# The selector matmuls of a decoder layer go from 32 rows to the 120 rows of their neighbours, with new orders on all engines

## The chip, the cores and the metric

The kernel runs on all eight NeuronCores of one Trainium2 chip, in two dies of four. Each core works on its own eight of the 64 sequences, with no exchange between them. The metric is the device time of the slowest core in microseconds. A core has TensorE (matmuls into the banks of PSUM; the profile shows the loading of its stationary operand as PEld), VectorE (DVE), ScalarE (ACT), GpSimd (POOL) and SyncE (SP, which only issues transfers here). Each engine works through its own list in order, and they signal each other through semaphores.

## The reference

One pre-norm decoder layer on x of 64 x 128 x 128 (batch, position, model):

```
x = x + attn(layernorm(x))            # 16 heads of 8, rope, alibi slopes, causal softmax, output projection
x = x + xattn(layernorm(x), ctx)      # one head over 120 context rows, masked by lengths, softmax, projection
x = x + moe(layernorm(x))             # 16 experts of width 128, 4 picked from 2 of 4 groups, and 2 shared experts
```

In the first part each head computes

```
scores = q k^T / sqrt(8) + slope * (pos_k - pos_q);  scores = where(causal, -1e9, scores)
attn   = softmax(scores);  out = attn v
```

The softmax subtracts the row's maximum, and the change is about the way that this maximum comes into the scores.

## The kernel before, in words

A core holds eight sequences ("batches" b = 0 to 7), in four quarters of two (the loads and projections) and two chunks of four (context projection, router, experts). The heads of one batch are handled in four units of four heads, 32 units in all.

q and k are each split into three bf16 parts. Six products of parts, the bias by position and the causal mask are stacked along the contraction, so that one bf16 matmul over ROWS = 120 partitions gives a head's whole score: 64 rows of mask and 7 groups of 8. The stacks of a quarter are filled by six transfers from SP (stack(h), L341 to L349), copies of the mask (FL) and one transfer of bias rows. Three stack buffers serve four quarters: stack(3) waits for the eighth T unit.

Each step has a short name and an index, and each engine has a list of them, written out by hand (TENSOR_ORDER, VECTOR_ORDER, SCALAR_ORDER, POOL_ORDER). An engine takes its list strictly in order and waits where a semaphore says so. The steps that matter here:

- A0 and N1: moments and normalisation of a quarter; A1, AQ, AK, AV: its transpose and projections; A3, B3, A4, B4: the splits of q (A) and k (B) into parts, spread over ScalarE, GpSimd and VectorE; MK: the masks of the second attention; XB: x with the output bias added.
- S.i: TensorE computes unit i's scores with queries on the partitions into bank pS (L836), VectorE takes the maxima over the keys (L660). The next S waits for that.
- M.b: for a batch, GpSimd doubles its 16 columns of maxima to 32 (L441), TensorE transposes them (L849), ScalarE writes the negated maxima as bf16 (L512) and VectorE the rest (L670). nm then holds, on 32 partitions, two bf16 parts of minus the maximum for each of 16 heads, for 128 queries.
- T.i: the scores once more, transposed (keys on the partitions), into bank pT (L865), with the maximum already subtracted; ScalarE takes the exponential into PT (L523). The next T waits for that.
- V.i: PT times v, with a column of ones for the sums (L879); U.b: ScalarE copies the result of a batch.
- C1 to C7, N2, P2, C6, XW, N3: per batch the normalisation of the attention, output projection, second layer norm, the second attention and the third layer norm. Each is a small matmul or transpose with a small copy behind it.
- W.0 to W.5: the expert weights in two parts (ScalarE L475, GpSimd L446). L3, R, K0 to K3: transposes, router and choice of experts for a chunk. E.i and F.i: an expert's gate and up matmuls (six over 512 columns, L949 to L951) and its down matmuls (L962), 18 a chunk; ScalarE scales F's result and GpSimd adds it up.

The maximum comes into T in two ways. For batches 4 to 7 a transfer (MD, L517) writes nm into the bias rows of the stack, and a T unit is four matmuls over 120 rows. For batches 0 to 3 (b < BY_CHOICE) it is a matmul of its own: of_head has a one for the two rows of each head, and for each of the four heads of a unit the selector matmul over 32 rows (L864) writes minus the maximum into the head's 128 columns of pT, and the score matmul over 120 rows (L865) is added to it. of_head is made once on GpSimd (step XK, L414) from the identity.

Of the kernel before, what the change touches and what calls it, by code (L numbers as in the profile page):

```python
# [70 lines left out]
def steps(table):  # L71
# [9 lines left out]
    L3.0 C1.4 S.30 T.21 M.6 R.0 E.0 V.20 T.22 S.31 C2.4 V.21 T.23 E.1 V.22 T.24 V.23 F.0 E.2 F.1 C3.4 T.25 E.3 M.7 C1.5 V.24 V.25 C2.5 T.26 F.2 C3.5
    E.4 T.27 V.26 F.3 T.28 E.5 C4.4 C4.5 V.27 F.4 T.29 E.6 F.5 C5.4 T.30 C5.5 E.7 V.28 F.6 V.29 C6.4 C6.5 E.8 F.7 C7.4 T.31 V.30 E.9 C7.5 F.8 C1.6
    E.10 V.31 F.9 C1.7 E.11 C2.6 C2.7 F.10 C3.6 C3.7 E.12 F.11 E.13 C4.6 C4.7 F.12 C5.6 C5.7 E.14 C6.6 F.13 C6.7 C7.6 C7.7 E.15 F.14 E.16 L3.1 F.15
    E.17 R.1 F.16 E.18 F.17 E.19 E.20 F.18 F.19 E.21 E.22 F.20 F.21 E.23 E.24 F.22 E.25 F.23 F.24 E.26 F.25 E.27 E.28 F.26 F.27 E.29 E.30 F.28 F.29
# [969 lines left out]
```

## Time and profile before

| | before |
|---|---|
| median of 3 runs | 221.72 us (220.93 to 222.76) |
| profiled execution, its time | 220.37 us |
| its slowest core (core 6), span | 218.3 us |
| spans of the eight cores | 213.5 to 218.3 us |
| mean granted TensorE clock, per core | 0.815 to 0.851 of full speed |
| TensorE busy, share of the span | 89% |
| VectorE, ScalarE, GpSimd busy | 62%, 55%, 47% |

Times in the profile are microseconds from the span's start unless marked ns. A matmul's row has a modelled end, so that the starts of neighbours tell more than the durations. The granted clock is TensorE's: 1.00 is 2.4 GHz and 0.50 is 1.2 GHz, the two levels seen here. A group "x4" in a timeline is four instructions of one line in one row. All rows are of core 6, the slowest, unless another core is named.

### The profile page before, as it was taken

How to read it: one execution, taken by the hardware profiler on the slowest of the kernel's cores; microseconds unless marked ns; L12 is line 12 of the kernel's file. 1: busy time of each engine (PE TensorE's matmuls, PEld its weight loads, DVE VectorE, ACT ScalarE, POOL GpSimd, SP SyncE). 2: the span in 40 equal slices, each digit the busy share in tenths (PEclk: the TensorE clock that was granted, in tenths of full speed). 3: DMA queues.
4: the chain of work that ended last, by engine and by line, in shares of the span. 5: the costliest groups of instructions: out<-in, count | busy, mean ns of one | idle time of the engine just before them, and what ended most of it. 6: DMA issues, size and time to landing. Idle time of an engine off the chain costs nothing.

```text
span 218.3 us, 3851 instructions; the slowest of 8 cores (213.5 to 218.3 us)
## 1 busy us (share of the span) xinstructions
PE 194.7 (89%) x1303; PEld 142.4 (65%) x1303; DVE 136.1 (62%) x349; ACT 119.0 (55%) x303; POOL 102.1 (47%) x137
## 2 busy tenths in 40 slices
...
PEclk9988755555555555558999999999999999999998
...
GB/s 123 221 75 120 72 166 233 104 204 3 3 24 27 48 192 76 2 2 2 5 0 0 5 2 3 0 0 2 3 0 0 51 2 0 0 0 3 2 0 50
DMA packets 10731, 9.93 MB, mean 45 GB/s; under 512 B 1792, under 2 KB 10304, under 8 KB 10304
## 3 DMA queue, kind: packets, MB, share of 16 engines
...
q8 instruction: 10, 0.16, 0.3%
...
## 4 chain that ended last, share of the span: by engine, by line
PE 63%; DVE 17%; POOL 5%; issue 4%; ACT 3%; DMA 2%; SPq 1%; POOLq 1%; DVEq 0%
PE pT L865 8%; PE pY L962 7%; PE pT L864 6%; PE pV L879 6%; PE pS L836 5%; PE pX L773 5%; PE pV L962 3%; DVE th L762 3%; DVE xn1T L768 3%; DMA xl<-x_dram 2%; PE pH L949 2%; PE pH L951 2%; PE pH L950 2%; POOL kmask L435 2%; PE pU L951 2%
## 5 line engine op out<-in xcount | busy, mean ns | idle before, releaser
L660 DVE TENSOR_REDUCE mx<-pS 128x4 f32<-128x512 f32 x32 | 22.0, 688 | 26.0 <-PE pS L836 25.8
L470 POOL TENSOR_TENSOR xw<-qr,xw 128x512 f32<-128x512 f32 x18 | 23.1, 1285 | 28.8 <-ACT qr L579 14.4
L523 ACT ACTIVATE PT<-pT 128x512 f32<-128x512 f32 x32 | 19.1, 598 | 30.5 <-PE pT L865 29.7
L470 POOL TENSOR_TENSOR xw<-kr,xw 128x512 f32<-128x512 f32 x18 | 23.2, 1288 | 14.8 <-ACT kr L579 13.8
L962 PE MATMUL pY<-w_d,xn1T 128*128 128x128 f32 x216 | 29.1, 278 | 0.0
L962 PEld LDWEIGHTS pY<-w_d,xn1T 128*128 128x128 f32 x216 | 27.1, 191 | 2.4 <-issue 1.4
L762 DVE SCALAR_TENSOR_TENSOR th<-th,pH 128x512 f32<-128x512 f32 x27 | 18.5, 684 | 14.2 <-ACT th L563 13.9
L865 PE MATMUL pT<-stacks 120*128 120x128 bf16 x128 | 25.4, 262 | 0.0
L836 PE MATMUL pS<-stacks 120*128 120x128 bf16 x128 | 18.8, 297 | 2.0 <-DVE mx L660 1.8
L579 ACT ACTIVATE qr<-pY,comb 128x128 f32<-128x128 f32 x56 | 15.9, 370 | 6.3 <-PE pY L962 6.3
L768 DVE SCALAR_TENSOR_TENSOR xn1T<-th,pU 128x512 f32<-128x512 f32 x27 | 18.5, 687 | 1.0
L563 ACT ACTIVATE th<-pH 128x512 f32<-128x512 f32 x27 | 16.4, 608 | 4.9 <-PE pH L951 4.5
L864 PE MATMUL pT<-nm,of_head 32*128 32x128 bf16 x64 | 18.1, 282 | 0.3 <-ACT PT L523 0.3
L879 PE MATMUL pV<-PT,Vs 128*9 128x128 f32 x256 | 16.2, 347 | 2.0 <-DVE nm L670 1.3
L865 PEld LDWEIGHTS pT<-stacks 120*128 120x128 bf16 x128 | 11.7, 107 | 8.9 <-issue 1.1
L836 PEld LDWEIGHTS pS<-stacks 120*128 120x128 bf16 x128 | 13.1, 133 | 6.0 <-DVE mx L660 3.1
L397 POOL TENSOR_TENSOR rstd<-mv,mhalf 128x1 f32<-128x1 f32 (+1 forms) x20 | 12.5, 623 | 5.0 <-DVE mv L603 3.4
L441 POOL COPY mx<-mx 128x16 f32<-128x16 f32 x8 | 2.0, 256 | 24.3 <-DVE mx L660 24.3
L395 POOL TENSOR_SCALAR mv<-mv 128x1 f32<-128x1 f32 (+1 forms) x19 | 5.0, 265 | 17.8 <-DVE mv L600 17.7
L579 ACT ACTIVATE kr<-pY,comb 128x128 f32<-128x128 f32 x36 | 10.3, 378 | 5.3 <-PE pY L962 3.8
L949 PE MATMUL pH<-x3h,gate_l 128*128 128x512 f32 x27 | 12.5, 462 | 0.5 <-DVE th L762 0.4
L864 PEld LDWEIGHTS pT<-nm,of_head 32*128 32x128 bf16 x64 | 6.3, 98 | 10.1 <-issue 3.3
...
## 6 DMA issues: line engine op xcount, KB each, us to landing
...
```

What stands on the lines that cost most here:

```text
L470: pool.tensor_tensor(so_far, yw[i % 2], so_far, ALU.add).then_inc(s.acc_ok, 1)
L523: act.activation(PT[:, i % 2, :], pT[:, :], ACT.Exp).then_inc(s.p_ok, 1)
L579: last = act.activation(yw[i % 2][:, q, :], bank[:, q * SEQ:(q + 1) * SEQ], ACT.Copy, scale=comb[:, m, q, e:e + 1])
L660: dve.reduce_max(mx[:, b % 2, u * HU:(u + 1) * HU], pS[:, :].rearrange("p (j k) -> p j k", j=HU), AX.X).then_inc(s.mx_ok, 1)
L762: dve.scalar_tensor_tensor(act_a[:, i % 2, :], th[:, i % 2, :], 1.0, H_BANK[SECOND[i]][:, :], ALU.add, ALU.mult).then_inc(s.a_ok, 1)
L768: dve.scalar_tensor_tensor(gb[:, i % 2, :], act_a[:, i % 2, :], 0.5, U_BANK[SECOND[i]][:, :], ALU.mult, ALU.mult).then_inc(s.g_ok, 1)
L836: last = pe.matmul(pS[:, j * SEQ:(j + 1) * SEQ], Qs[b // QB][0:ROWS, h, seq], Ks[b // QB][0:ROWS, h, seq], start=True, stop=True)
L864: pe.matmul(cols, of_head[:, h:h + 1].broadcast_to([2 * HEADS, SEQ]), nm[:, b % 2, :], start=True, stop=False)
L865: last = pe.matmul(cols, Ks[b // QB][0:ROWS, h, seq], Qs[b // QB][0:ROWS, h, seq], start=b >= BY_CHOICE, stop=True)
L879: last = pe.matmul(pV[j * TILE:j * TILE + VC, u * SEQ:(u + 1) * SEQ], Vs[:, b // NB, b % NB, u * HU + j, :], PT[:, i % 2, j * SEQ:(j + 1) ...
L949: pe.matmul(bank, lo[:, e, :], x3h[:, m], start=True, stop=False)
L962: last = pe.matmul(Y_BANK[SECOND[i]][:, q * SEQ:(q + 1) * SEQ], gb[:, i % 2, q * SEQ:(q + 1) * SEQ], w_d[:, e, :], start=True, stop=True)
```

## The change

nm and of_head get 128 partitions instead of 32. Both are cleared once on GpSimd, and only their first 32 partitions are written afterwards. The selector matmul reads 120 rows of each instead of 32: 88 rows of zeros are added to its sum. So all matmuls of S and T are over 120 rows and give 128 rows of output. Two clearings are added to step MS, with the counts that wait for them (XK on GpSimd, the first M on VectorE, K0), and the transfers and the writes of nm name their 32 rows. The number of matmuls is unchanged.

The four lists of steps are laid out anew. The steps are the same; their order on each engine differs. All that the prediction speaks of can be read from the lists.

```diff
 TENSOR_ORDER = steps("""
-    A1.0 AK.0 AQ.0 A1.1 AV.0 A1.2 AK.1 AQ.1 AV.1 AK.2 VW.0 AQ.2 A1.3 VW.1 S.0 S.1 AK.3 S.2 S.3 AQ.3 S.4 M.0 AV.2 S.5 T.0 S.6 T.1 S.7 V.0 T.2 S.8 V.1
-    M.1 T.3 V.2 S.9 T.4 S.10 V.3 T.5 S.11 V.4 C1.0 T.6 S.12 V.5 M.2 C2.0 T.7 S.13 C3.0 V.6 V.7 S.14 T.8 C1.1 S.15 T.9 C2.1 V.8 S.16 C4.0 C3.1 T.10
...
+    A1.0 AQ.0 AK.0 A1.1 AV.0 AK.1 AQ.1 A1.2 AK.2 VW.0 AV.1 AQ.2 VW.1 S.0 A1.3 S.1 S.2 AQ.3 S.3 AK.3 S.4 M.0 AV.2 S.5 T.0 S.6 T.1 V.0 S.7 T.2 V.1 S.8
+    M.1 T.3 V.2 S.9 V.3 T.4 S.10 C1.0 T.5 S.11 V.4 T.6 S.12 M.2 C2.0 V.5 T.7 S.13 C3.0 V.6 V.7 S.14 T.8 C1.1 S.15 T.9 V.8 C2.1 S.16 C4.0 T.10 C3.1 V.9
+    M.3 S.17 T.11 V.10 C5.0 S.18 T.12 V.11 S.19 C6.0 C4.1 T.13 S.20 C5.1 C7.0 V.12 T.14 S.21 V.13 C1.2 C6.1 S.22 T.15 C7.1 C2.2 S.23 V.14 V.15 C3.2
+    M.4 C1.3 S.24 AV.3 M.5 C2.3 S.25 C4.2 C3.3 S.26 C5.2 S.27 T.16 C4.3 T.17 C5.3 C6.2 S.28 V.16 C7.2 C6.3 T.18 V.17 C7.3 V.18 S.29 T.19 S.30 V.19
+    L3.0 C1.4 S.31 T.20 M.6 R.0 T.21 C2.4 E.0 V.20 T.22 C3.4 T.23 V.21 E.1 F.0 V.22 V.23 T.24 E.2 T.25 M.7 C1.5 F.1 T.26 E.3 C2.5 V.24 F.2 C3.5 E.4
...
 VECTOR_ORDER = steps("""
-    A0.0 A0.1 N1.0 FL.2 N1.1 A0.2 AK.0 AQ.0 A3.0 N1.2 FL.3 A0.3 AK.1 A4.0 FL.6 AQ.1 AK.2 FL.7 N1.3 AQ.2 A3.1 FL.10 S.0 A4.1 S.1 A3.2 S.2 S.3 FL.11 S.4
...
+    A0.0 A0.1 N1.0 FL.2 N1.1 FL.3 AQ.0 AK.0 A0.2 A3.0 A0.3 N1.2 AK.1 A4.0 N1.3 A3.1 AQ.1 AK.2 FL.6 FL.7 FL.10 AQ.2 S.0 A4.1 S.1 S.2 S.3 S.4 M.0 A3.2
...
 SCALAR_ORDER = steps("""
-    FL.0 A1.0 A1.1 B3.0 A3.0 B4.0 AV.0 A4.0 FL.1 A1.2 FL.4 A3.1 VW.0 B3.1 AV.1 A4.1 FL.5 B4.1 A1.3 A3.2 B3.2 FL.8 FL.9 VW.1 M.0 B4.2 A4.2 T.0 T.1 T.2
-    M.1 B3.3 T.3 T.4 U.0 T.5 W.0 T.6 M.2 C2.0 T.7 U.1 A3.3 T.8 W.1 C2.1 T.9 C4.0 W.2 T.10 B4.3 M.3 P2.0 T.11 A4.3 C4.1 C6.0 T.12 U.2 P2.1 T.13 W.3
-    C6.1 T.14 W.4 T.15 W.5 U.3 AV.2 M.4 C2.2 MD.4 C2.3 M.5 AV.3 C4.2 MD.5 T.16 C4.3 P2.2 T.17 C6.2 P2.3 C6.3 T.18 T.19 U.4 T.20 L3.0 T.21 M.6 R.0 MD.6
...
+    FL.0 A1.0 A1.1 A3.0 B3.0 A4.0 AV.0 B4.0 FL.1 A1.2 B3.1 FL.4 FL.5 VW.0 AV.1 A3.1 B4.1 VW.1 A3.2 A4.1 A1.3 FL.8 FL.9 B3.2 M.0 A4.2 T.0 T.1 A3.3 T.2
+    M.1 B4.2 T.3 U.0 T.4 T.5 T.6 C2.0 B3.3 M.2 T.7 AV.2 U.1 A4.3 T.8 T.9 C2.1 W.0 T.10 M.3 B4.3 C4.0 T.11 P2.0 T.12 U.2 C4.1 C6.0 T.13 W.1 P2.1 T.14
+    C6.1 T.15 C2.2 U.3 M.4 MD.4 W.2 C2.3 M.5 W.3 W.4 C4.2 W.5 T.16 C4.3 P2.2 T.17 C6.2 P2.3 AV.3 C6.3 T.18 MD.5 T.19 U.4 L3.0 T.20 M.6 R.0 T.21 E.0
...
 POOL_ORDER = steps("""
-    MS.0 A0.0 A0.1 A0.2 A3.0 MK.0 MK.1 MK.2 A4.0 XK.0 MK.3 A0.3 A3.1 XB.0 A4.1 M.0 A3.2 XB.1 MK.4 M.1 XB.2 XB.3 A4.2 M.2 MK.5 W.0 XW.0 N2.0 M.3 A3.3
-    N2.1 W.1 A4.3 XW.1 C6.0 C6.1 W.2 M.4 N3.0 N3.1 W.3 M.5 N2.2 N2.3 W.4 XW.2 C6.2 C6.3 XW.3 N3.2 N3.3 W.5 M.6 F.0 MK.6 M.7 XW.4 F.1 N2.4 N2.5 F.2
...
+    MS.0 A0.0 A0.1 A3.0 A0.2 A0.3 A4.0 XK.0 A3.1 MK.0 MK.1 XB.0 XB.1 A4.1 A3.2 M.0 M.1 A3.3 XB.2 A4.2 M.2 MK.2 N2.0 M.3 MK.3 MK.4 N2.1 XW.0 XW.1 W.0
+    C6.0 A4.3 C6.1 N3.0 M.4 W.1 N3.1 M.5 N2.2 W.2 N2.3 XW.2 W.3 C6.2 C6.3 M.6 XW.3 N3.2 N3.3 W.4 W.5 M.7 F.0 F.1 XB.3 F.2 N2.4 N2.5 F.3 F.4 XW.4 MK.5
...
-        nm = sb("nm", [2 * HEADS, 2, SEQ], BF16)
-        of_head = sb("of_head", [2 * HEADS, HEADS], BF16)
+        nm = sb("nm", [128, 2, SEQ], BF16)
+        of_head = sb("of_head", [128, HEADS], BF16)
...
                     pool.memset(choice[:, :, :], SENTINEL).then_inc(s.cleared, 1)
+                    pool.memset(nm[:, :, :], 0.0).then_inc(s.cleared, 1)
+                    pool.memset(of_head[:, :], 0.0).then_inc(s.cleared, 1)
                 if step == "XK":
                     pool.wait_ge(s.qa_in, 16)
-                    pool.tensor_tensor(of_head[:, :], idf[0:2 * HEADS, 0:HEADS], idf[0:2 * HEADS, HEADS:2 * HEADS], ALU.add).then_inc(s.of_head_ok, 1)
+                    pool.wait_ge(s.cleared, 7)
+                    pool.tensor_tensor(of_head[0:2 * HEADS, :], idf[0:2 * HEADS, 0:HEADS], idf[0:2 * HEADS, HEADS:2 * HEADS], ALU.add).then_inc(s.of_head_ok, 1)
...
                     dve.wait_ge(s.nm_hi, i + 1)
+                    if i == 0:
+                        dve.wait_ge(s.cleared, 7)
...
-                            pe.matmul(cols, of_head[:, h:h + 1].broadcast_to([2 * HEADS, SEQ]), nm[:, b % 2, :], start=True, stop=False)
+                            pe.matmul(cols, of_head[0:ROWS, h:h + 1].broadcast_to([ROWS, SEQ]), nm[0:ROWS, b % 2, :], start=True, stop=False)
```

## Rows read from the trace of the kernel before

**Rows 1.** The page: busy time of each engine, and the granted clock in 40 slices.
```profile
PE 194.7 (89%) x1303; PEld 142.4 (65%) x1303; DVE 136.1 (62%) x349; ACT 119.0 (55%) x303; POOL 102.1 (47%) x137
PEclk9988755555555555558999999999999999999998
```

**Rows 2.** Busy us by stretch: from:to, length, engines, granted clock, DMA share, GB/s.
```profile
33.50:84.00 50.50, 50.24 (x334) 26.13 (x334) 20.65 (x50) 18.54 (x40) 15.06 (x25) 0.50 0.30 94
```

**Rows 3.** Timeline of TensorE, one unit: start us, us, engine, line, operation.
```profile
60.89 0.63 PE L836 MATMUL pS<-stacks 120*128 120x128 bf16 x4
61.46 0.28 PE L864 MATMUL pT<-nm,of_head 32*128 32x128 bf16 x1
61.68 0.29 PE L865 MATMUL pT<-stacks 120*128 120x128 bf16 x1
61.90 0.28 PE L864 MATMUL pT<-nm,of_head 32*128 32x128 bf16 x1
...
63.06 0.42 PE L773 MATMUL pX<-q_sb,at 128*128 128x128 f32 x1
```

**Rows 4.** Timeline of TensorE behind the stage, at half clock, batch 4.
```profile
93.17 0.61 PE L836 MATMUL pS<-stacks 120*128 120x128 bf16 x4
93.57 0.63 PE L865 MATMUL pT<-stacks 120*128 120x128 bf16 x4
93.99 0.73 PE L907 MATMUL pX<-ctxs,xn2T 128*128 128x120 f32 x2
```

**Rows 5.** Timeline of TensorE on core 0, the first T unit, at full clock.
```profile
30.29 0.23 PE L864 MATMUL pT<-nm,of_head 32*128 32x128 bf16 x1
30.45 0.23 PE L865 MATMUL pT<-stacks 120*128 120x128 bf16 x1
```

**Rows 6.** Timeline of TensorE, at full clock.
```profile
105.26 0.39 PE L836 MATMUL pS<-stacks 120*128 120x128 bf16 x4
105.48 0.39 PE L865 MATMUL pT<-stacks 120*128 120x128 bf16 x4
```

**Rows 7.** Core 0, by line: durations in ns, first and last start in us.
```profile
L864 PE MATMUL pT<-nm,of_head x64: 224/282/283, 30.3 to 79.4; 32*128 32x128 bf16 x64
...
L949 PE MATMUL pH<-x3h,gate_l x27: 389/476/504, 102.2 to 200.5; 128*128 128x512 f32 x27
```

**Rows 8.** Busy us by stretch on core 0, columns as in rows 2.
```profile
34.00:79.00 45.00, 45.00 (x306) 23.19 (x298) 19.13 (x48) 17.66 (x39) 14.68 (x23) 0.50 0.32 93
...
85.00:88.00 3.00, 1.98 (x14) 1.31 (x13) 2.47 (x10) 0.81 (x3) 1.12 (x4) 1.00 0.01 3
```

**Rows 9.** Timeline of ScalarE, two Exps at full clock.
```profile
101.47 0.60 ACT L523 ACTIVATE PT<-pT 128x512 f32<-128x512 f32 x1 [1.10 <-PE pT L865]
...
103.09 0.59 ACT L523 ACTIVATE PT<-pT 128x512 f32<-128x512 f32 x1
```

**Rows 10.** Timeline of GpSimd at the start.
```profile
0.72 0.20 POOL L385 MEMSET ones_r<- 128x128 f32 x1 [0.29 <-POOLq L1048]
...
5.50 0.71 POOL L397 TENSOR_TENSOR rstd<-mv,mhalf 128x2 f32<-128x2 f32 x1 [3.40 <-DVE mv L603]
...
13.92 0.66 POOL L431 CAST len_f<-len_i 128x8 f32<-128x8 int32 x1
...
18.24 0.67 POOL L420 TENSOR_TENSOR split<-qr,split 128x256 bf16<-128x256 f32 x1
```

**Rows 11.** GpSimd's share of W.3 to W.5, by line.
```profile
L446 POOL TENSOR_TENSOR up_l<-up_raw,up_h x3: 1807/1808/1811, 84.3 to 102.4; 128x768 fp32r<-128x768 f32 x3
```

**Rows 12.** Busy us behind the stage, columns as in rows 2.
```profile
85.00:100.00 15.00, 13.56 (x90) 9.79 (x86) 10.35 (x29) 6.00 (x19) 6.71 (x12) 0.50 0.00 1
```

**Rows 13.** Timeline of TensorE, an E step's first matmul and the F behind it.
```profile
113.73 0.48 PE L949 MATMUL pH<-x3h,gate_l 128*128 128x512 f32 x1
...
115.20 1.05 PE L962 MATMUL pY<-w_d,xn1T 128*128 128x128 f32 x8
```

**Rows 14.** Busy us by stretch on core 5, columns as in rows 2.
```profile
100.00:107.00 7.00, 7.00 (x40) 5.48 (x39) 4.24 (x12) 2.77 (x7) 0.00 (x0) 0.51 0.01 4
```

More of the change, by code:

```diff
@@ L81 @@
[L81 to L84, printed above, removed]
@@ new lines @@
+    M.4 C1.3 S.24 AV.3 M.5 C2.3 S.25 C4.2 C3.3 S.26 C5.2 S.27 T.16 C4.3 T.17 C5.3 C6.2 S.28 V.16 C7.2 C6.3 T.18 V.17 C7.3 V.18 S.29 T.19 S.30 V.19
+    L3.0 C1.4 S.31 T.20 M.6 R.0 T.21 C2.4 E.0 V.20 T.22 C3.4 T.23 V.21 E.1 F.0 V.22 V.23 T.24 E.2 T.25 M.7 C1.5 F.1 T.26 E.3 C2.5 V.24 F.2 C3.5 E.4
+    F.3 V.25 V.26 T.27 E.5 T.28 C4.4 F.4 V.27 C4.5 E.6 F.5 C5.4 T.29 V.28 E.7 T.30 F.6 T.31 V.29 E.8 F.7 V.30 V.31 C5.5 E.9 C6.4 C6.5 F.8 C7.4 C7.5
+    E.10 C1.6 F.9 C1.7 E.11 C2.6 C2.7 F.10 C3.6 C3.7 E.12 F.11 E.13 C4.6 C4.7 F.12 C5.6 C5.7 E.14 C6.6 F.13 C6.7 C7.6 C7.7 E.15 F.14 E.16 L3.1 F.15
@@ L86 @@
+    E.17 R.1 F.16 E.18 F.17 E.19 E.20 F.18 E.21 F.19 F.20 E.22 E.23 F.21 F.22 E.24 E.25 F.23 E.26 F.24 E.27 F.25 E.28 F.26 E.29 F.27 F.28 E.30 E.31
+    F.29 E.32 F.30 E.33 F.31 F.32 E.34 F.33 E.35 F.34 F.35
 """)
 VECTOR_ORDER = steps("""
-    A0.0 A0.1 N1.0 FL.2 N1.1 A0.2 AK.0 AQ.0 A3.0 N1.2 FL.3 A0.3 AK.1 A4.0 FL.6 AQ.1 AK.2 FL.7 N1.3 AQ.2 A3.1 FL.10 S.0 A4.1 S.1 A3.2 S.2 S.3 FL.11 S.4
-    M.0 A4.2 S.5 S.6 S.7 AK.3 S.8 M.1 S.9 S.10 AQ.3 S.11 C1.0 S.12 A3.3 M.2 S.13 C3.0 S.14 C1.1 S.15 N2.0 S.16 C3.1 C5.0 S.17 M.3 N2.1 S.18 C5.1 S.19
@@ new lines @@
+    S.5 AQ.3 S.6 S.7 S.8 A4.2 M.1 S.9 AK.3 S.10 C1.0 S.11 FL.11 S.12 M.2 S.13 C3.0 S.14 C1.1 S.15 N2.0 S.16 A3.3 C3.1 S.17 M.3 C5.0 S.18 N2.1 A4.3
+    S.19 S.20 C5.1 C7.0 S.21 C1.2 S.22 N3.0 C7.1 S.23 C3.2 M.4 C1.3 S.24 N2.2 N3.1 S.25 C3.3 S.26 M.5 C5.2 N2.3 S.27 C5.3 S.28 C7.2 C7.3 S.29 N3.2
+    N3.3 S.30 C1.4 L3.0 S.31 M.6 K0.0 K1.0 E.0 K2.0 E.1 K3.0 E.2 M.7 C1.5 C3.4 E.3 C3.5 E.4 N2.4 N2.5 E.5 E.6 C5.4 E.7 E.8 C5.5 E.9 C7.4 C7.5 E.10
+    C1.6 N3.4 C1.7 N3.5 E.11 C3.6 C3.7 E.12 N2.6 N2.7 E.13 C5.6 C5.7 E.14 C7.6 C7.7 E.15 N3.6 N3.7 E.16 L3.1 E.17 K0.1 K1.1 E.18 K2.1 E.19 E.20 K3.1
@@ L95 @@
+    E.21 E.22 E.23 E.24 E.25 E.26 E.27 E.28 E.29 E.30 E.31 E.32 E.33 E.34 E.35
 """)
 SCALAR_ORDER = steps("""
[L98 to L100 removed]
@@ L105 @@
+    E.16 L3.1 F.15 E.17 R.1 F.16 E.18 E.19 F.17 E.20 E.21 F.18 F.19 E.22 F.20 E.23 F.21 E.24 F.22 E.25 E.26 F.23 F.24 E.27 E.28 F.25 F.26 E.29 F.27
+    F.28 E.30 E.31 E.32 F.29 F.30 E.33 F.31 F.32 E.34 E.35 F.33 F.34 F.35
 """)
 POOL_ORDER = steps("""
-    MS.0 A0.0 A0.1 A0.2 A3.0 MK.0 MK.1 MK.2 A4.0 XK.0 MK.3 A0.3 A3.1 XB.0 A4.1 M.0 A3.2 XB.1 MK.4 M.1 XB.2 XB.3 A4.2 M.2 MK.5 W.0 XW.0 N2.0 M.3 A3.3
-    N2.1 W.1 A4.3 XW.1 C6.0 C6.1 W.2 M.4 N3.0 N3.1 W.3 M.5 N2.2 N2.3 W.4 XW.2 C6.2 C6.3 XW.3 N3.2 N3.3 W.5 M.6 F.0 MK.6 M.7 XW.4 F.1 N2.4 N2.5 F.2
@@ L112 @@
+    F.5 F.6 C6.4 C6.5 XW.5 MK.6 F.7 F.8 N3.4 N3.5 MK.7 N2.6 F.9 N2.7 F.10 F.11 XW.6 C6.6 C6.7 XW.7 F.12 F.13 N3.6 N3.7 F.14 F.15 F.16 F.17 F.18 F.19
+    F.20 F.21 F.22 F.23 F.24 F.25 F.26 F.27 F.28 F.29 F.30 F.31 F.32 F.33 F.34 F.35
 """)
```

21 lines of the change are left out of this document (5 added, 16 removed).

## The prediction

> **What bounds the kernel now.** First the page: TensorE is busy 89% of the span, no other engine over 62%, and the clock row stands at half in 13 of its 40 slices [rows 1]. The profiled execution took 220.37 us and its slowest core spans 218.3; the median of the runs shown, 221.72, is 1.35 above it. Then the same core cut into stages [rows 2]: from the first T step (33.5 us) to the end of the sixteenth (84.0) TensorE is busy 50.24 of 50.50 us, at 1.2 GHz throughout, while VectorE has 20.65 us of work, ScalarE 18.54, GpSimd 15.06. TensorE alone sets the pace there, 50.5 / 16 = 3.16 us for each unit of four heads. In the last third of the page TensorE is full again, at 2.4 GHz: what is saved ahead of the experts moves them forward whole.
>
> Then the timeline of one unit of that stage [rows 3]. The selector matmul (32 rows) and the score matmul (120 rows) alternate and start 0.22 us apart: 1.60 us for eight, from 61.46 to 63.06. Matmuls of one shape go twice as fast at the same clock: four of S in 0.40 us, four of T of the later batches in 0.42 [rows 4], 0.105 each. At 2.4 GHz it is the same picture: core 0 entered the stage at full clock and has 0.16 us from one to the next [rows 5], against 0.22 for four of one shape, 0.055 each [rows 6]. It is the change of rows that costs, not the second write into the same columns: from a score matmul to the next head's selector, which writes other columns, it takes the same 0.22 us (61.68 to 61.90) as into the same columns (61.46 to 61.68) [rows 3].
>
> [...]
>
> **The change, part by part.**
> *The shape.* Sixteen T units (batches 0 to 3) keep their 128 matmuls, now all on 120 rows. At 1.2 GHz eight cost 8 x 0.105 = 0.84 us instead of 1.60: 0.76 less, 12.2 over 16 units. The step from S into T costs 0.57 us now (60.89 to 61.46) and 0.40 without the switch (rows 4): 0.17 more for the units that follow an S, about half of them, 1.4 us. Together 13.6 us of TensorE time; if the clock stays low and nothing else steps in, the stage falls to 36.9 us, 2.3 a unit.
>
> *The clock.* Core 0 has 1.2 GHz from 34 to 79 us, with TensorE busy all 45 of them, and 2.4 GHz from 85 to 88, soon after its last selector matmul at 79.4 [rows 7, 8]. The mixed pairs leave the array idle half of the time, though the row calls it busy; without them I expect 2.4 GHz early in the stage. TensorE's work there is then some 18.4 us, and it is the bound no more. Next is the single pT bank: a T of 2 x 0.22 = 0.44 us (rows 6), 0.17 for the last one to end, 0.60 of Exp, 0.1 of handover: 1.3 us a unit as the floor; VectorE needs 20.65 / 16 = 1.29. The queues are in order and each will sometimes wait for another: at full clock the nearest two Exps of the trace follow each other by 1.62 us [rows 9]. They have only four matmuls in T and little of C1 to C7 between them, so I take 2.0 us a unit, 32 in all: 18.5 saved. The ends: 13.6 with the clock low all the time, and 50.5 - 16 x 1.62 = 24.6 with the rhythm of rows 9.
>
> *The start.* On GpSimd the length copy, the query mask and three key masks stand from 13.92 to 18.24, and only then comes A4.0, for which the first stack transfers wait [rows 10]; a fourth mask stands ahead of A0.3, which holds up N1.3 and so A1.3 and, behind that, S.0 on TensorE. The new orders put A0.3 and A4.0 ahead of all masks and S.0 ahead of A1.3. Against it: A4.0 now stands behind A0.3, which needs x of quarter 3, and VectorE has its fills, AK and AQ before S.0 as ever. Between nothing and those 4.3 us; I take 2.0, the middle, as VectorE is the next in line.
>
> *Memsets, waits, nm.* Two memsets more on GpSimd ahead of A0.0: 0.20 us for one of 128x128, so at most 0.4 for both, in 3.40 us in which GpSimd waits for VectorE [rows 10]; without that cover they would delay the first normalisation by as much. The new waits for the cleared count are over by then; behind them stand XK on GpSimd and M.0 on VectorE, both later than 18 us. The nm transfers keep their 32 rows; MD.5 moves behind T.18, with T.19 and its V still ahead of T.20, which needs it. Nothing charged.
>
> *Stack 3.* SP's list is unchanged; stack(3) is let go by the eighth T unit, now earlier. Of its splits A3.3 and A4.3 move up on ScalarE, but B3.3 goes from T.2 to T.6 and the last on GpSimd, A4.3, behind C6.0, which waits for P2.0 (behind T.11). From there to S.24 (behind T.15) are at least three units, 6 us, for a subtraction and a transfer. Nothing charged; it is in the third case below.
>
> *Between the stage and the experts.* From the last selector matmul to the first E core 0 takes 22.8 us, partly at full clock [rows 7]. Core 6 has half clock there to 100 us and TensorE busy 13.56 of 15 [rows 12], core 0 at full clock 1.98 of 3 [rows 8]: chains of small steps bound it once the clock is up, so full clock throughout is worth little, some 0.5 us. On ScalarE W.3 and W.4 now stand ahead of C4.2, and on GpSimd W.4 and W.5 behind N3.3, 1.81 us each [rows 11], beside the 5 us from N3.3 over L3.0 to the first E. I let the gain and these cancel, 1 us either way.
>
> Sum: 18.5 + 2.0 = 20.5 us off the profiled 220.37, 199.9; with the 1.35 us to the median 201.2, said as **201 us**.
>
> **The rivals.**
> *Half clock stays (30%).* The pairs are mended, but the slowest core sees 1.2 GHz through the stage. For: on core 6 it stayed from 85 to 100 us with TensorE busy 13.56 of 15 and no selector matmul left [rows 12]. Against: core 0. It saves 13.6 and 1.5 of the start: 206.6 us.
> *Another wait takes over (10%).* Exp, reduce, the C chains or stack 3 stall TensorE, say 2.7 us a unit (43.2 in all) with the start unchanged: 7.3 us saved, 214.4. For: ScalarE's idle time ahead of almost every Exp goes, and with it the room for its other steps. Against: no engine but TensorE has over 1.3 us of work a unit.
> *No gain (5%).* Either the weights cannot be loaded ahead on equal rows, or the accumulation costs the 0.22 us; then only the start moves: 219 to 222 us. Rows 4 speak against the first, the equal steps of rows 3 against the second.
> *Slower (5%).* The clock falls among the experts, a dense stretch at 2.4 GHz. An E step takes 1.47 us and an F 1.05 [rows 13], 2.5 together, at 1.2 GHz as much again. Core 5 had half clock from 100 to 107 us with TensorE busy throughout [rows 14], so it exists near their start. Eight or nine of 36 experts at half clock eat the gain; twelve give 201 + 30 = 231. Against: the slowest core holds full clock from the 20th slice to the last but one [rows 1].
> *Forecast (50%).*
>
> **How the numbers follow.** The forecast's own range is 196 (24.6 us saved, nothing at the start) to 205; with the half-clock case, 205 to 208, it holds 80%. Range 195 to 208.5. A measurement here tells 1%, 2.2 us, from no change. Faster by over 1%: forecast, half clock and the third case, 0.90; the rest is 0.05 and 0.05.
>
> **What would show it.** Shape: the T matmuls of batches 0 to 3 start 0.105 us apart at half clock, 0.06 at full. Clock: the tenths row reads 9 instead of 5 from about 40 us. Stage: first to last selector matmul in 30 to 37 us, not 50, TensorE under 90% busy at full clock, and Exp as a releaser ahead of the T matmuls. Start: first S near 22 us. After: last selector to first E in 22 to 24 us, from there to the end 111 us as on core 0 before (102.2 to 213.5). If the pair still takes 0.22 us, the first step is wrong; if it takes 0.12 at full clock and the stage still 45 us, the estimate of the next bound is.

## The result, and the profile after

The changed kernel took 196.75 us as the median of four timed runs (194.4 to 203.73), against 221.81 (220.93 to 222.76) for the kernel before on the same chip: a ratio of 0.878 [0.869, 0.888]. The ratio leaves out executions in which the cores of one die ran longer at a lower granted clock than those of the other, and the profiled ones of the changed kernel (195.85 us) and of one later run (e17) are of that kind. The two that the ratio rests on took 194.4 and 195.15 us; a second profile of the changed kernel, a1, stands beside the first in the table of medians below. Timed again later the changed kernel took 195.62 us, 0.878 [0.872, 0.883]. The forecast said 201, range 195 to 208.5: faster, as it said, but by 26 to 27 us instead of 21, and with 194.8 us, the middle of those two, just under the range.

The slowest core of the profiled execution is core 6 again, with a span of 193.9. Busy times, and the granted clock in 40 slices (here 4.85 us each), as in [rows 1]:

```profile
PE 166.2 (86%) x1303; PEld 131.5 (68%) x1303; DVE 137.1 (71%) x349; ACT 118.2 (61%) x303; POOL 100.0 (52%) x139
...
PEclk9969978999999657579999999999999999999996
```

The work is the same (VectorE 136.1 us before, 137.1 now; ScalarE 119.0 and 118.2), TensorE's records are 28.5 us shorter, and where the row of fives was, only the slices 14 to 18 still stand below 9, some 63 to 87 us, behind the stage. Core 6 cut at the prediction's marks:

| core 6, us | before | after | saved | charged |
|---|---|---|---|---|
| start to first selector matmul | 33.5 | 31.3 | 2.2 | 2.0 |
| first to last selector matmul | 50.2 | 25.5 | 24.7 | 18.5 |
| last selector to first E | 23.4 | 25.3 | -1.9 | 0 |
| first E to the end | 111.2 | 111.8 | -0.6 | 0 |
| span | 218.3 | 193.9 | 24.4 | 20.5 |

The stage itself, in the view of busy times by stretch (length; TensorE, its loads, VectorE, ScalarE, GpSimd; granted clock, DMA share, GB/s), with the two stretches behind it that stand at full clock and the two at half:

```profile
31.30:57.00 25.70, 22.84 (x343) 16.31 (x341) 22.01 (x53) 16.48 (x39) 12.65 (x23) 1.00 0.57 164
57.00:64.40 7.40, 5.37 (x53) 3.45 (x51) 6.45 (x17) 3.59 (x9) 4.38 (x7) 1.00 0.45 150
64.40:74.60 10.20, 7.90 (x59) 5.32 (x60) 6.60 (x17) 5.08 (x14) 6.15 (x11) 0.50 0.01 2
74.60:78.10 3.50, 1.67 (x23) 1.11 (x21) 3.35 (x5) 1.19 (x2) 3.22 (x4) 0.99 0.00 0
78.10:84.90 6.80, 6.80 (x34) 5.72 (x32) 4.41 (x18) 3.53 (x9) 1.33 (x2) 0.50 0.01 2
```

Against [rows 2]: the clock is 1.00 instead of 0.50, TensorE's 50.24 us have become 22.84, and VectorE, with 22.01 of 25.70 us, is nearly as full as TensorE. A unit takes 25.5 / 15 = 1.70 us. The first pairs of the stage, timeline of TensorE:

```profile
31.29 0.23 PE L869 MATMUL pT<-nm,of_head 120*128 120x128 bf16 x1
31.35 0.22 PE L870 MATMUL pT<-stacks 120*128 120x128 bf16 x1
31.41 0.22 PE L869 MATMUL pT<-nm,of_head 120*128 120x128 bf16 x1
31.46 0.22 PE L870 MATMUL pT<-stacks 120*128 120x128 bf16 x1
```

The starts are 0.055 us apart where [rows 5] has 0.16 and [rows 3] 0.22. A unit's eight matmuls begin within 0.4 us.

All later runs were cut in the same way. Medians over the eight cores, us (a1 is the changed kernel again; e11, e13 and e18 have selector matmuls in later batches too, so that these marks do not fit them):

| kernel | first S | first selector | stage | last selector to E | E to end | span |
|---|---|---|---|---|---|---|
| before | 23.7 | 32.05 | 49.5 | 23.1 | 111.3 | 216.5 |
| after | 22.0 | 29.1 | 25.5 | 24.9 | 112.1 | 191.6 |
| a1_changed_again | 21.95 | 29.6 | 25.6 | 24.25 | 111.65 | 191.4 |
| e1_shape_only | 24.2 | 32.95 | 25.8 | 21.4 | 110.8 | 190.95 |
| e2_orders_only | 22.3 | 29.45 | 49.2 | 22.8 | 112.5 | 214.3 |
| e4_rows64 | 21.75 | 28.85 | 49.6 | 22.4 | 112.2 | 212.5 |
| e4b_rows96 | 21.9 | 29.05 | 25.7 | 24.0 | 111.9 | 190.75 |
| e3b_grouped32 | 22.15 | 28.85 | 25.9 | 24.1 | 111.7 | 190.85 |
| e5b_double_selector | 21.95 | 28.7 | 27.4 | 23.3 | 112.0 | 192.15 |
| e6b_more_reduce | 22.4 | 31.05 | 28.3 | 24.1 | 111.9 | 195.75 |
| e10_hybrid | 22.15 | 29.0 | 29.4 | 21.3 | 110.8 | 190.15 |
| e12_hybrid2 | 21.95 | 28.5 | 25.6 | 23.8 | 111.6 | 190.15 |
| e14_no_low | 22.1 | 29.65 | 24.1 | 22.6 | 111.5 | 188.3 |
| e15_filler | 22.7 | 29.75 | 25.8 | 21.3 | 111.3 | 188.9 |
| e16_filler_start | 22.05 | 28.85 | 26.2 | 21.4 | 111.5 | 188.6 |
| e17_hybrid2_filler | 22.65 | 29.65 | 26.6 | 24.1 | 112.3 | 192.2 |

### The profile page after: what moved, and what is told of

Its sections match the earlier page's. It is cut to its first block, busy times and chain, and to the rows that moved or that the text cites. A ratio compares the mean times of both kernels' runs of the same rounds, so it can differ in the third digit from the quotient of the medians.

```text
span 193.6 us, 3854 instructions; the slowest of 8 cores (189.3 to 193.9 us)
## 1 busy us (share of the span) xinstructions
PE 165.1 (85%) x1303; PEld 130.4 (67%) x1303; DVE 137.3 (71%) x349; ACT 118.3 (61%) x303; POOL 99.8 (52%) x139
## 4 chain that ended last, share of the span: by engine, by line
PE 49%; DVE 19%; DMA 9%; POOL 6%; issue 5%; ACT 5%; SPq 2%; POOLq 1%; ACTq 1%; DVEq 0%
PE pY L967 9%; DMA stacks<-split 6%; PE pV L884 4%; POOL xw L473 3%; PE pX L778 3%; DMA xl<-x_dram 3%; PE pT L870 3%; PE pV L967 3%; PE pS L841 3%; PE pH L954 3%; DVE mx L663 2%; DVE xn L611 2%; DVE x L611 2%; PE pU L956 2%; PE pH L956 2%
## 5 line engine op out<-in xcount | busy, mean ns | idle before, releaser
L473 POOL TENSOR_TENSOR xw<-qr,xw 128x512 f32<-128x512 f32 x18 | 23.0, 1277 | 24.6 <-ACT qr L584 16.8
L473 POOL TENSOR_TENSOR xw<-kr,xw 128x512 f32<-128x512 f32 x18 | 23.1, 1284 | 20.6 <-ACT kr L582 20.2
L767 DVE SCALAR_TENSOR_TENSOR th<-th,pH 128x512 f32<-128x512 f32 x27 | 18.4, 683 | 16.7 <-ACT th L566 16.6
L773 DVE SCALAR_TENSOR_TENSOR xn1T<-th,pU 128x512 f32<-128x512 f32 x27 | 18.5, 687 | 1.9 <-PE pY L967 1.1
L841 PE MATMUL pS<-stacks 120*128 120x128 bf16 x128 | 13.5, 232 | 4.5 <-DVE mx L663 3.4
L870 PE MATMUL pT<-stacks 120*128 120x128 bf16 x128 | 16.4, 235 | 0.4 <-ACT PT L526 0.4
L841 PEld LDWEIGHTS pS<-stacks 120*128 120x128 bf16 x128 | 8.7, 104 | 9.5 <-DVE mx L663 7.0
L954 PE MATMUL pH<-x3h,gate_l 128*128 128x512 f32 x27 | 13.3, 492 | 0.1
L582 ACT ACTIVATE kr<-pV,comb 128x128 f32<-128x128 f32 x36 | 10.3, 371 | 4.9 <-DVE comb L762 2.5
L884 PE MATMUL pV<-PT,Vs 128*9 128x128 f32 x256 | 12.8, 289 | 0.0
L486 ACT ACTIVATE stacks<-mask_sb 64x2048 bf16<-64x2048 bf16 x6 | 11.2, 1898 | 2.2 <-DMA mask_sb<-mask_rows_dram 2.2
L954 PE MATMUL pU<-x3h,up_l 128*128 128x512 f32 x27 | 10.9, 404 | 0.0
L956 PE MATMUL pU<-x3h,up_h 128*128 128x512 f32 x27 | 10.9, 403 | 0.0
```

Source lines behind the costliest of these rows:

```text
L473: pool.tensor_tensor(so_far, yw[i % 2], so_far, ALU.add).then_inc(s.acc_ok, 1)
L582: last = act.activation(yw[i % 2][:, q, :], bank[:, q * SEQ:(q + 1) * SEQ], ACT.Copy, scale=comb[:, m, q, e:e + 1])
L767: dve.scalar_tensor_tensor(act_a[:, i % 2, :], th[:, i % 2, :], 1.0, H_BANK[SECOND[i]][:, :], ALU.add, ALU.mult).then_inc(s.a_ok, 1)
L773: dve.scalar_tensor_tensor(gb[:, i % 2, :], act_a[:, i % 2, :], 0.5, U_BANK[SECOND[i]][:, :], ALU.mult, ALU.mult).then_inc(s.g_ok, 1)
L841: last = pe.matmul(pS[:, j * SEQ:(j + 1) * SEQ], Qs[b // QB][0:ROWS, h, seq], Ks[b // QB][0:ROWS, h, seq], start=True, stop=True)
L870: last = pe.matmul(cols, Ks[b // QB][0:ROWS, h, seq], Qs[b // QB][0:ROWS, h, seq], start=b >= BY_CHOICE, stop=True)
```

## The experiments

Every diff is against the changed kernel.

### Which half of the change does it: e1_shape_only, e2_orders_only

```diff
 # e1: the four lists of steps are those of the kernel before; 120 rows kept
 # e2: the new lists kept; nm, of_head and the selector matmul as before:
-pe.matmul(cols, of_head[0:ROWS, h:h + 1].broadcast_to([ROWS, SEQ]), nm[0:ROWS, b % 2, :], start=True, stop=False)
+pe.matmul(cols, of_head[:, h:h + 1].broadcast_to([2 * HEADS, SEQ]), nm[:, b % 2, :], start=True, stop=False)
```

> The 120-row selector with the old orders on all engines. Theory (the shape carries the gain, the orders a little at the start): T matmuls of batches 0 to 3 start 0.055 us apart at full clock, the stage from first to last selector takes 26 to 29 us instead of 50, the first selector stays at 30 to 33 us; time 197 to 201 us. Rival (the new orders are needed to use the faster T): the shape alone leaves 35 us or more in the stage, time 206 us or more.

> The new orders with the old 32-row selector. Theory: only the start moves, by 2 us; the stage stays at 49 to 51 us at half clock; time 218 to 221 us. Rival (the orders carry a good part): under 215 us.

e1 took 194.9 us, 0.879 [0.876, 0.883]; e2 took 218.06, 0.980 [0.972, 0.989]. The shape alone gives all that the whole change gives, and e1 came out 2 us under what was expected of it. The table shows why the orders add nothing to it: beside e1 they bring the first selector matmul forward by 3.85 us and give back 3.5 between the stage and the first E, and 1.3 behind it (by a1: 3.35, 2.85 and 0.85). With 32 rows, where that later stretch does not get longer, they are worth 2%. e2's stage on core 0 is that of [rows 2] again (length; TensorE, loads, VectorE, ScalarE, GpSimd; clock, DMA share, GB/s):

```profile
30.70:80.70 50.00, 49.53 (x339) 26.46 (x337) 22.20 (x54) 17.09 (x39) 14.06 (x23) 0.53 0.30 95
```

VectorE has the same 22 us to do as in the changed kernel, but in twice the time, and waits for TensorE: 19.8 us in 13 waits for bank pS alone.

### How many rows: e4_rows64, e4b_rows96

```diff
-pe.matmul(cols, of_head[0:ROWS, h:h + 1].broadcast_to([ROWS, SEQ]), nm[0:ROWS, b % 2, :], start=True, stop=False)
+pe.matmul(cols, of_head[0:64, h:h + 1].broadcast_to([64, SEQ]), nm[0:64, b % 2, :], start=True, stop=False)   # e4b: 96
```

> As the changed kernel, but the selector matmul reads 64 rows (32 of them zeros) instead of 120, in alternation with the 120-row score matmuls. [...]

> The selector matmul reads 96 rows, the score matmul 120, in alternation. [...]

Two outcomes stood against each other. If 64 rows cost as much as 32, e4 would take 217 to 220 us, if they cost nothing, 194 to 197. If 96 cost nothing, e4b would take 194 to 198 us, if any number other than the neighbour's 120 costs, 216 to 220.

e4 took 217.4 us, 0.978 [0.970, 0.986], no better than 32 rows with the same lists (e2); e4b took 194.69 in a single run, as 120 rows. All 64 selector matmuls of core 0 in each (duration min/median/max in ns, first and last start), e4 and then e4b:

```profile
L869 PE MATMUL pT<-nm,of_head x64: 226/286/286, 28.3 to 77.9; 64*128 64x128 bf16 x64
```

```profile
L869 PE MATMUL pT<-nm,of_head x64: 219/219/232, 28.0 to 53.8; 96*128 96x128 bf16 x64
```

The first pairs of the stage, timeline of TensorE on core 0 at full clock, again e4 and then e4b:

```profile
28.26 0.23 PE L869 MATMUL pT<-nm,of_head 64*128 64x128 bf16 x1
28.42 0.23 PE L870 MATMUL pT<-stacks 120*128 120x128 bf16 x1
28.58 0.23 PE L869 MATMUL pT<-nm,of_head 64*128 64x128 bf16 x1
```

```profile
28.03 0.23 PE L869 MATMUL pT<-nm,of_head 96*128 96x128 bf16 x1
28.09 0.22 PE L870 MATMUL pT<-stacks 120*128 120x128 bf16 x1
28.15 0.22 PE L869 MATMUL pT<-nm,of_head 96*128 96x128 bf16 x1
```

64 rows beside 120 start 0.16 us apart, as 32 do [rows 5], and the stage is 49.6 us; 96 beside 120 start 0.06 apart, against the 0.055 of 120 beside 120, and the stage is 25.7 us. So unequal rows do not cost by being unequal: of the three numbers tried beside 120, 32 and 64 cost the same and 96 next to nothing. Where between 64 and 96 that changes, and why, no run shows.

### The change of rows, or the adding up: e3b_grouped32

The selector matmuls keep 32 rows, but a unit's four come first and its four score matmuls behind them, so that the rows change twice a unit and not eight times, while all that is added up stays.

```diff
+if b < BY_CHOICE:
+    for j in range(HU):
+        pe.matmul(pT[:, j * SEQ:(j + 1) * SEQ], of_head[0:32, ...], nm[0:32, b % 2, :], start=j == 0, stop=False)
 for j in range(HU): ...
-        pe.matmul(cols, of_head[0:ROWS, ...], nm[0:ROWS, b % 2, :], start=True, stop=False)
-        last = pe.matmul(cols, ..., start=b >= BY_CHOICE, stop=True)
+        last = pe.matmul(cols, ..., start=b >= BY_CHOICE, stop=b >= BY_CHOICE or j == HU - 1)
```

> As the changed kernel, but the selector keeps 32 rows and a T unit issues its four selector matmuls first and its four score matmuls after them. Theory (a change of rows costs, not 32 rows as such): two changes a unit instead of eight, full clock in most of the stage, time 194 to 199 us. Rival A (a 32-row matmul is slow in itself): each selector at least 0.1 us from the next at full clock. Rival B (the clock falls because of 32-row matmuls, in whatever order they stand): half clock in the stage, 8 x 0.105 us and two changes a unit, stage of 37 us or more, 205 us or more.

196.0 us, 0.883 [0.871, 0.894]. Timeline of TensorE on core 0, one unit between an S and the projections behind it:

```profile
40.94 0.40 PE L841 MATMUL pS<-stacks 120*128 120x128 bf16 x4
41.27 0.39 PE L867 MATMUL pT<-nm,of_head 32*128 32x128 bf16 x4
41.59 0.40 PE L871 MATMUL pT<-stacks 120*128 120x128 bf16 x4
41.82 0.61 PE L778 MATMUL pX<-q_sb,Uc 128*128 128x128 f32 x4
```

Groups of one shape follow each other after 0.33, 0.32 and 0.23 us: four matmuls are 0.22 (the last), a change of rows adds 0.1. The second write into the same columns is there all the same, so the rival of the accumulation has fallen. The clock is 1.00 through the stage on this core, and the stage 25.9 us in the median. What cost the time was alternating, not the 32 rows.

### What bounds the stage now: e5b_double_selector, e6b_more_reduce

```diff
+pe.matmul(cols, of_head[0:ROWS, ...], nm[0:ROWS, b % 2, :], start=False, stop=False)      # e5b: a second selector per head
+dve.reduce_max(spare[:, 2 * i:2 * i + 2], pS[:, 0:2 * SEQ]..., AX.X)                       # e6b: behind each of the first 16 S
```

> As the changed kernel, but every selector matmul is issued twice, the second time added up (the maximum is subtracted twice, which the division by the sum takes out again): 64 matmuls more, 3.5 us of TensorE time at full clock in the stage. Theory (VectorE sets the pace of the stage, 22.01 of 25.7 us busy): most of it is hidden, stage under 1.5 us longer, time 194 to 197 us. Rival (TensorE is still the bound): the whole 3.5 us comes, 198 to 200 us.

> As the changed kernel, but for batches 0 to 3 VectorE first takes the maxima of two of the four heads of each unit into a tile that nobody reads: 16 reductions of 128x256 more, some 0.35 to 0.4 us each, 6 us of VectorE time. Theory (VectorE sets the pace of the stage): the stage grows by 4 to 6 us, time 199 to 202 us. Rival (the loop over pT and Exp, or TensorE, sets it): under 2 us.

e5b: 196.94 us, 0.889 [0.880, 0.897]. Its 64 matmuls more are 64 x 0.055 = 3.5 us of TensorE; the stage grew by 1.9. e6b: 200.04 us, 0.901 [0.896, 0.907]. Of its 16 reductions of 0.42 us, five stand ahead of the first selector, which came 1.95 later; the other eleven are 4.6 us of VectorE in the stage, which grew by 2.8. Both times lie in the expected ranges, but neither stage grew as either side expected (under 1.5 or the whole 3.5; 4 to 6 or under 2). The stretches of the stage on core 0, e5b and then e6b (columns as above):

```profile
28.40:55.70 27.30, 26.13 (x406) 19.74 (x404) 22.58 (x53) 16.93 (x39) 12.56 (x23) 1.00 0.65 171
```

```profile
31.50:60.00 28.50, 22.71 (x343) 16.29 (x341) 25.40 (x64) 16.60 (x39) 12.72 (x23) 1.00 0.50 145
```

Each addition costs 54 to 61% of itself: TensorE and VectorE carry the stage together, handing bank pS to and fro. The waits of both in the changed kernel's stage say the same (core 6, 31.3 to 57 us; us in total, times, longest), first TensorE's, then VectorE's:

```profile
PE pS L841 <- DVE mx L663: 1.3, 4, 0.4
PE pX L778 <- DVE xn L611: 1.2, 1, 1.2
PE pX L854 <- POOL mx L444: 0.3, 1, 0.3
```

```profile
DVE mx L663 <- PE pS L841: 1.9, 4, 0.6
DVE nm L675 <- ACT high L515: 0.7, 1, 0.7
DVE rsum L680 <- PE pX L778: 0.5, 2, 0.2
DVE sm L702 <- PE pX L912: 0.2, 1, 0.2
```

Each waits for the other in four places, and none of these waits of TensorE is for Exp.

### Can the early start and the short way to the experts be had together: e10 to e13

e10 takes the new lists up to T.12 and the old ones from there; e12 switches at the end of the 16 units. e11 and e13 are the same with the selector for six batches.

```diff
-BY_CHOICE = 4
+BY_CHOICE = 6      # e11 and e13 only
```

> The 120-row selector with the new orders up to about the thirteenth T unit and the old ones from there on. Theory (the new orders win 2 to 3 us at the start and lose 2 to 3 between the stage and the experts, where W.3 and W.4 stand ahead of C4.2 on ScalarE; both parts are independent): first selector at 28 to 31 us as in the changed kernel, from the last selector to the first E 22 to 23 us as with the old orders, time 191.5 to 193.5 us. Rival (the start's gain is given back whatever the later order, by the clock or by stack 3): 194 to 196 us, as each order alone.

> As the kernel before it in this list, and six batches instead of four take their maximum by the selector matmul, so that two of the four small transfers of nm go, and their waits. Eight units get four matmuls more, 0.23 us each at full clock, 1.8 us, in a stretch where TensorE waits for others. Theory: no longer than the hybrid, perhaps 0.5 to 1 us shorter, as the chain from M.4 to the first T of batch 4 loses a transfer; 191 to 193 us. Rival (TensorE's time there is on the path): 1 to 2 us longer than the hybrid.

> The 120-row selector, the new orders to the end of the sixteenth T unit, the old ones behind it, and ScalarE's W.2 to W.5 spread out (W.2 ahead of T.15, W.3 behind it, W.4 and W.5 behind C4.2). Theory (the first hybrid lost 3.9 us of its stage because the old order has C4.1 straight behind T.12, and TensorE waited 6.5 us there; start, stage and the part behind are otherwise independent): stage 25.5 to 26 us, from the last selector to the first E 21 to 23 us, rest 111 us, time 190 to 193 us. Rival (what the start wins is lost behind it in every order): 194 to 196 us.

> As the kernel before it in this list, with six batches instead of four on the selector matmul: two small transfers and their waits less, 32 matmuls of 120 rows more. In the first hybrid the same step gave nothing or 1.5 us. Theory: 0 to 1.5 us shorter than the kernel before it. Rival (TensorE's time there is on the path): 1 to 2 us longer.

196.91 us, 0.887 [0.881, 0.894]; 195.23, 0.880 [0.873, 0.886]; 194.87, 0.877 [0.872, 0.881]; 195.6, 0.879 [0.874, 0.884]. None can be told from the changed kernel as faster, so the gains of the two orders did not add up as the theory had it. e12 keeps the stage (25.6), but its way to the first E is 23.8, not the 21 to 23 expected. e10 has the short way (21.3 and 110.8) but a stage of 29.4: at the seam TensorE, between T.12 and T.13, waits for a transpose whose input VectorE normalises beside one of GpSimd's subtractions (core 0):

```profile
50.75 0.33 PE L778 MATMUL pX<-q_sb,xn 128*128 128x128 f32 x1 [1.50 <-DVE xn L611]
```

That wait is less than half of the 3.9 us by which the stage is longer than in the changed kernel. Behind it this core also has half clock for 6.8 us of the stage (busy times by stretch, columns as above):

```profile
52.10:58.90 6.80, 5.83 (x51) 4.11 (x49) 3.24 (x9) 3.19 (x7) 6.13 (x8) 0.50 0.41 127
```

### VectorE beside GpSimd's subtractions: e14_no_low

Timeline of the changed kernel on core 6, behind the stage:

```profile
66.30 1.98 DVE L611 TENSOR_SCALAR xn<-x,mv,rstd 128x128 f32<-128x128 f32 x1
66.39 1.80 POOL L449 TENSOR_TENSOR up_l<-up_raw,up_h 128x768 fp32r<-128x768 f32 x1
...
68.33 0.47 PE L778 MATMUL pX<-q_sb,xn 128*128 128x128 f32 x1 [1.43 <-DVE xn L611]
```

The same instruction took 0.34 us at 62.13 with GpSimd at rest. Here it ends at 68.28, just behind the subtraction (68.19), and TensorE waits 1.43 us for it. VectorE's record starts 0.09 us ahead of GpSimd's and is 1.64 us longer than the short one, beside an instruction of 1.80. By what the one holds up the other, the trace does not show. In e14 the subtraction becomes a clearing of the same tile:

```diff
-pool.tensor_tensor(lo[:, third(i), :], raw[:, third(i), :], hi[:, third(i), :].bitcast(F32), ALU.subtract)
+pool.memset(lo[:, third(i), :].bitcast(F32), 0.0)
```

> As the changed kernel, but GpSimd clears the low parts of the expert weights instead of subtracting for them (so the correction that they bring is left out): the six operations of 1.81 us, which read two operands, become clearings of about 1 us that read none. Theory (a normalisation on VectorE, 0.33 us by itself, takes 1.5 to 2.3 us while one of these subtractions runs, and the chains behind the stage wait for it): every such row falls to about 0.33 us, and 2 to 4 us go between the last selector and the first E; time 191 to 194 us. Rival (the long rows are waits that something else would fill): under 1 us.

192.49 us, 0.865 [0.859, 0.872]. GpSimd's instruction takes 0.74 us instead of 1.81 (timeline of e14, core 6):

```profile
61.45 0.74 POOL L449 MEMSET up_l<- 128x768 f32 x1
```

The stage is 1.4 us shorter, the way to the first E 2.3 (1.65 by a1). One part of the expectation failed: the normalisation beside this clearing still takes 0.77 us, not 0.33 (and the expectation's 2.3 us beside a subtraction is a row of two, 2.29 on core 6 of e1; single ones reach 1.98), and ends 0.08 us behind it (61.50 to 62.27), although the clearing reads nothing, and two beside the last two clearings take 1.68 together. What was won is that GpSimd's instruction is shorter. This bounds what the subtractions cost where they stand; it is not a version of the kernel.

### The half clock behind the stage: e15_filler, e16_filler_start

What TensorE waits for there in the changed kernel (core 6, 57 to 82 us; us in total, times, longest) is mostly one small step after another:

```profile
PE pX L778 <- DVE xn L611: 1.4, 1, 1.4
PE pY L778 <- DVE x L611: 1.3, 1, 1.3
PE pX L912 <- ACT xn2T L478: 1.1, 1, 1.1
PE pS L841 <- DVE mx L663: 0.8, 2, 0.6
```

The second of them is again a normalisation beside a subtraction; for the third, ScalarE has the weight copies W.3 and W.4 ahead of it (1.56 us from 63.50).

e15 puts 16 matmuls that nothing reads, each over 512 columns of ones, between TensorE's steps from C1.3 to S.28; e16 adds 14 more among the projections at the start.

```diff
-    M.4 C1.3 S.24 AV.3 M.5 C2.3 S.25 C4.2 ...
+    M.4 C1.3 X.0 S.24 X.1 AV.3 M.5 X.2 C2.3 X.3 S.25 X.4 C4.2 ...
+if step == "X": pe.matmul(pU[:, :]..., ones_r[:, :], ones_r[:, :]..., start=True, stop=True)
```

> As the changed kernel, with 16 matmuls of 128x512 on a tile of ones into a bank that is free then, spread over TensorE's list from C1.3 to S.28, 0.22 us each at full clock, 3.5 us together. Theory (the clock falls to half behind the stage because TensorE idles in the chains there, and that costs little, since the chains bound that part): the clock stays at or near full to the first E, and the time stays within 1 us of the changed kernel. Rival A (the fall of the clock costs 2 to 3 us there): 192 to 193.5 us. Rival B (fillers only lie in the way): 1 to 3 us longer, with the clock falling as before.

> The changed kernel with the 16 fillers behind the stage and 14 more at the start, from AV.0 to S.4, into the bank that V uses later. Theory (three of eight cores fall to half clock ahead of the stage and start it at 31 us instead of 28 to 29; a busier TensorE keeps them up): all cores start the stage at 28 to 29.5 us, slowest core 1 to 2 us shorter than with the 16 alone, 190 to 192 us. Rival (the start is bound by transfers and VectorE, and fillers lie in the way): no gain or 1 us more.

e15: 192.55 us, 0.866 [0.860, 0.872]. Core 6 by stretches:

```profile
57.00:64.00 7.00, 6.50 (x76) 4.89 (x74) 5.96 (x18) 2.80 (x7) 3.88 (x8) 0.98 0.49 155
64.00:75.00 11.00, 9.46 (x97) 6.10 (x94) 7.76 (x22) 7.30 (x20) 8.70 (x14) 1.00 0.01 3
75.00:82.00 7.00, 5.40 (x50) 4.21 (x50) 6.08 (x19) 4.12 (x11) 3.05 (x3) 1.00 0.00 0
```

and the clock in 40 slices of the slowest core of e15:

```profile
PEclk9969978999969999999999999999999999999996
```

Where the changed kernel has half clock from 64.4 to 74.6 and from 78.1 to 84.9, full clock stands, and the way to the first E falls from 24.9 us (24.25 in a1) to 21.3, although TensorE has 16 matmuls more to do. The time is that of rival A (the fall of the clock costs 2 to 3 us there), not that of the theory. e16 took 192.85 us (192.54 to 193.49 in six runs), 0.871 [0.868, 0.874], against 0.878 [0.872, 0.883] for the changed kernel in the same comparison. Its eight cores do reach the first selector evenly, at 28.6 to 29.7 us, where e15's are spread from 28.4 to 31.7, but the time is no shorter for it, not the 190 to 192 us expected. Its median and e15's are the lowest of all complete versions; e15's interval, [0.860, 0.872], ends where a1's begins and overlaps that of the first measurement, e16's overlaps both, so that the gain of some 2 us is likely rather than certain.

### Everything together, and the changed kernel again: e17, e18, a1

e17 is e12 with 16 fillers as in e15, e18 is e13 with 30 as in e16, a1 the changed kernel unaltered.

> The second hybrid of orders with the 16 fillers. Theory (the longer part behind the stage comes from the clock, not from the new order): same as fillers on the changed kernel, 191.5 to 193 us. Rival (orders and clock both count and add up): 190 to 191.5 us.

> The second hybrid, six batches on the selector matmul, fillers at the start and behind the stage. If what each gave adds up: 189 to 191 us; if they win the same time: 191 to 193 us.

> The changed kernel as it is, beside the three that follow, since comparisons of different calls stand on different runs of the kernel before: 194 to 196 us.

194.59 us, 0.876 [0.870, 0.882]; 194.88, 0.878 [0.873, 0.883]; 195.62, 0.878 [0.872, 0.883]. e17 and e18 missed both of their expected ranges; only a1 came as expected. With the old orders behind the stage the fillers bring nothing that can be told: in e17 the granted clock between the last selector and the first E is 0.89 to 0.94 on the eight cores (0.72 to 0.78 in the changed kernel), and that way is still 24.1 us. The traces show a part of what holds it: on core 3 of e17 four of the six normalisations in that stretch are long (1.27, 1.27, 1.84 and 1.81 us), on core 2 of e15 two (1.26 and 1.82). Whether that is all was not tried.

## Why the prediction was right or wrong

The time came out just under the range, because one term of the sum was too small by 6.2 us; the mechanism was right in its first two steps.

- **The shape.** Right in mechanism and price. It said 0.105 us apart at half clock, 0.06 at full; the pairs stand 0.055 apart at full clock. The change of rows was the cost (e3b, e4, e4b), not the second write. The rival "No gain", 219 to 222 us, has fallen in both its forms: on equal rows, with a weight load of its own for each matmul (341 loads for 343 matmuls in the stage, core 6) and with the second write into the same columns, it is 0.055 us from start to start.
- **The clock.** Right: 1.00 from the first pair on, on all eight cores (in a1 one core of the eight has 0.94). The traces give the clock as a share of full speed; the prediction's 2.4 and 1.2 GHz are names for 1.00 and 0.50. That the mixed pairs leave the array idle was the author's estimate, from 0.22 us against 0.105; what the runs show is the clock with and without them. e2 is the counterpart: with 32 rows core 0 has TensorE busy 49.53 of 50.00 us of the stage and a clock of 0.53. The rival that kept half clock (30%) has fallen; it leant on core 6 after the stage, where the clock does fall (0.50 from 85 to 100 us, [rows 12]) and still does (0.50 from 64.4 to 74.6).
- **The step that failed: "I take 2.0 us a unit, 32 in all: 18.5 saved".** It measured 1.70, a stage of 25.5 us and 24.7 saved. This is the term of the sum that was mis-sized, by 6.2 us. (In the floor of 1.3 us beside it the 0.1 of handover stands in no row of the prediction; core 0 of e4 has 0.04 us from the end of a T to Exp and 0.05 from Exp to the next T, 29.61 to 30.30 us.) The value was raised above the rhythm of [rows 9] because the first batches carry more work in a unit; but in those 1.62 us VectorE already was busy for 1.49 (core 6, 101.47 to 103.09), and 1.70 is 5% from them. That they came so near is partly luck: they are one pair of Exps, and not the nearest, as the text has it. In the same trace, at full clock, two stand 1.09 us apart:

```profile
109.41 0.60 ACT L523 ACTIVATE PT<-pT 128x512 f32<-128x512 f32 x1 [0.76 <-PE pT L865]
110.50 0.60 ACT L523 ACTIVATE PT<-pT 128x512 f32<-128x512 f32 x1 [0.49 <-PE pT L865]
```

It also named the wrong neighbour. Exp was to be seen as a releaser ahead of the T matmuls, and ends none of TensorE's waits in the stage; the maxima do, 1.3 us ahead of S in four waits. And TensorE was to be "the bound no more", with 18.4 us of work; its records cover 22.84 of 25.70 us, and both it and VectorE pay more than half for what is added to them (e5b, e6b).

- **The range.** Its low end took that term at its best, 24.6, and at the same time "nothing at the start". The two have nothing to do with each other, and both came out on the good side. It also leaves out the 1.35 us to the median: 220.37 - 24.6 + 1.35 is 197.1, not 196. With the start's own middle, 2.0, the low end would have been 220.37 - 24.6 - 2.0 + 1.35 = 195.1, with its full 4.3 us 192.8.
- **The start.** The 2.0 charged measured 2.2 on core 6 and 2.95 in the median of the cores (2.45 in a1); first S at 22.0 in the median, as said ("near 22"). e1 shows it to be the orders' work: without them the first selector stands at 32.95.
- **Between the stage and the experts.** Charged 0 with 1 either way; it cost 1.9 on core 6 and 1.8 in the median (1.15 in a1), 24.9 us where 22 to 24 was said. Two prices in it were too low. "Full clock throughout is worth some 0.5 us": the fillers took 3.6 off (2.95 by a1). And of the weight splits only their own 1.81 us were counted, not what VectorE does beside them: between the last selector and the first E, GpSimd has 15.3 us of work on every core of the changed kernel and 12.1 to 12.2 in e1, whose way is 21.4. How the 3.5 us between those two divide between clock (0.72 to 0.78 against 0.77 to 1.00) and subtractions stays open, since e14 and e15 each change both the waits and the clock.
- **From the first E on.** 111 said, 112.1 measured, 111.65 in a1 (111.3 before, 110.8 in e1): the new orders cost about a microsecond here, unexplained.
- **Memsets, waits, nm, stack 3.** Nothing charged. e1, which has them with the old orders, reaches the first S 0.5 us and the first selector 0.9 us later than the kernel before; whether the two clearings do that was not tried by itself, so the term is between 0 and 0.9. In the stage nothing of them or of stack 3 was seen.
- **The other rivals.** "Another wait takes over" wanted a stage of 43.2 us, which measured 25.5. "Slower" wanted half clock among the experts; in the clock row above, every slice from the 19th to the last but one reads 9.
- **What came out by cancelling.** The sum was 4 us short on the profiled execution: 6.2 too little for the stage, 0.2 for the start, less 1.9 and 0.6 for the two later stretches.
